# The down product of a sorted 32-sample expert MLP moved from one step to two steps behind its up and gate products

## The edit

TensorE runs the quarters of sample s and then the down product of sample s - 2. The hidden values of a sample are stored at the end of its step and loaded in the next step; they are split at the head of the step after that. The down chunks of a run are converted in its third step and not in its second, or in the first steps of the next run if the run is shorter. GpSimd loads the up and gate chunks of the next run ahead of the down chunks of this one. The last sample's hidden values take the way through DRAM like the others, into a buffer of their own, and the TensorE transposes and their identity are gone. After the last quarters three down products are left, of samples B - 3, B - 2 and B - 1.

```diff
@@ -137,6 +136,7 @@
...
         x1, hidden = [x1_0, x1_1], [hidden_0, hidden_1]
+        last_hid_t = place("last_hid_t", H, offset=xg_at)
         resid, result_0, result_1 = over(hs_at, "row_", [D, D, D])
...
@@ -270,43 +270,53 @@
...
-            def shuffle(s, n):
+            def store_turned_hidden(s, n):
...
                 sp.dma_start(hid_dram[n], hid_turned[:, :]).then_inc(hid_stored, 16)
-                sp.wait_ge(hid_lo_ready, s)
+            def load_hidden(s, n, into, used):
+                if used:
+                    sp.wait_ge(hid_lo_ready, s)
                 sp.wait_ge(hid_stored, s * 16 + 16)
...
                 for j in range(NQ):
-                    sp.dma_start(hid_t[j * QUAD:(j + 1) * QUAD, :].rearrange("b (i m) -> b i m", i=NQ), quads[j]).then_inc(hid_loaded, 16)
+                    sp.dma_start(into[j * QUAD:(j + 1) * QUAD, :].rearrange("b (i m) -> b i m", i=NQ), quads[j]).then_inc(hid_loaded, 16)
             def step(s, n, start=None, ahead_ends=False):
-                if start is None:
-                    store(s - 2, n)
+                if start is None or start >= 3:
+                    store(s - 3, 1 - n)
+                if start != 0:
+                    load_hidden(s - 1, 1 - n, hid_t, start != 1)
                 if not ahead_ends:
...
                     load_x1(s + 2, n)
-                if start != 0:
-                    sp.wait_ge(d_seeded, s)
-                load_resid(s)
-                shuffle(s, n)
+                if start == 0:
+                    load_resid(0)
+                elif start != 1:
+                    sp.wait_ge(d_seeded, s - 1)
+                    load_resid(s - 1)
+                store_turned_hidden(s, n)
...
             sp.wait_ge(nat_stored, 16 * NQ * G)
-            step(0, 0, start=0)
-            step(1, 1, start=1)
-            with sp.Fori(1, B // 2 - 1) as i:
+            for s in range(4):
+                step(s, s % 2, start=s)
+            with sp.Fori(2, B // 2 - 1) as i:
                 step(i * 2, 0)
...
             step(B - 2, 0, ahead_ends=True)
-            store(B - 3, 1)
+            step(B - 1, 1, ahead_ends=True)
             sp.wait_ge(d_seeded, B - 1)
             load_resid(B - 1)
+            load_hidden(B - 1, 1, last_hid_t, False)
+            store(B - 3, 1)
             store(B - 2, 0)
...
@@ -355,26 +360,27 @@
...
                 pool.wait_ge(raw_mid_free, MID)
-                pool.wait_ge(raw_down_free, DN)
                 pool.wait_ge(x1_loaded[1], 16)
...
                 load_bias(expert, BIAS)
-                for c in range(CHUNKS):
+                for c in range(UG):
                     load_chunk(expert, c)
-                pool.wait_ge(bias_down_loaded, 16)
-                load_bias_down(expert, BIAS)
-            with pool.Fori(2, E) as r:
+            with pool.Fori(1, E) as r:
                 with pool.If(runs > r):
+                    with pool.If(runs > r + 1):
+                        expert = entry(pool, T_EXPERT, r + 1, E - 1)
+                        wait_converted(EARLY - 1, r)
+                        pool.wait_ge(bias_loaded, r * 16 + 16)
+                        load_bias(expert, ((r + 1) % 2) * BIAS)
+                        for c in range(UG):
+                            wait_converted(c, r)
+                            load_chunk(expert, c)
                     expert = entry(pool, T_EXPERT, r, E - 1)
-                    wait_converted(EARLY - 1, r - 1)
-                    pool.wait_ge(bias_loaded, r * 16)
-                    load_bias(expert, (r % 2) * BIAS)
-                    for c in range(CHUNKS):
+                    for c in range(UG, CHUNKS):
                         wait_converted(c, r - 1)
                         load_chunk(expert, c)
                     pool.wait_ge(bias_down_loaded, r * 16)
...
@@ -473,11 +479,11 @@
...
-            def last_hidden_high(half):
-                act.wait_ge(t_done, half + 1)
-                cols = slice(half * N, (half + 1) * N)
-                nc.scalar.activation(x1_split[0][:, cols], t_ps[half][:, :], ACT.Copy).then_inc(hid_hi_ready, 1)
+            def last_hidden_high():
+                act.wait_ge(hid_loaded, B * 16 * NQ)
+                nc.scalar.activation(x1_split[0][:, :].rearrange("p (k i a) -> p i k a", k=KH, i=NQ),
+                                     last_hid_t[:, :].rearrange("p (i k a) -> p i k a", k=KH, i=NQ), ACT.Copy).then_inc(hid_hi_ready, 1)
...
@@ -514,24 +520,24 @@
...
                         with act.If(word // 4 % 2 > 0):
-                            weights_high(before - 1, s - 1, down)
+                            weights_high(before - 1, s - 2, down)
                     if ends:
...
                 word = entry(act, T_WORD, s, 255)
-                before = act.snap(entry(act, T_WORD, s - 1, 255) // 8) if start is None else None
+                before = act.snap(entry(act, T_WORD, s - 2, 255) // 8) if start is None or start >= 3 else None
                 if not last:
                     next_run = act.snap(word // 8 + word // 2 % 2)
-                if start is None:
-                    finish(s - 2, n)
+                if start is None or start >= 2:
+                    hidden_high(s - 2)
+                if start is None or start >= 3:
+                    finish(s - 3, 1 - n)
                 if start != 0:
...
                 silu(s, 0, start != 0)
-                if start != 0:
-                    hidden_high(s - 1)
-                switch(word, s, down=() if start is not None else range(UG, CHUNKS), ends=() if last else range(0, 2), before=before)
+                switch(word, s, down=() if start is not None and start < 3 else range(UG, CHUNKS), ends=() if last else range(0, 2), before=before)
                 if not last:
...
@@ -554,19 +560,25 @@
...
                 store_x1(G - 1, 1, blocks)
-            step(0, 0, start=0)
-            step(1, 1, start=1)
-            with act.Fori(1, B // 2 - 1) as i:
+            for s in range(4):
+                step(s, s % 2, start=s)
+            with act.Fori(2, B // 2 - 1) as i:
                 step(i * 2, 0)
...
             step(B - 1, 1, last=True)
-            word = entry(act, T_WORD, B - 1, 255)
-            with act.If(word % 2 > 0):
-                weights_high(word // 8 - 1, B - 1, range(UG, CHUNKS))
-            last_hidden_high(0)
-            last_hidden_high(1)
+            hidden_high(B - 2)
+            finish(B - 3, 1)
+            def last_down(s):
+                word = entry(act, T_WORD, s, 255)
+                with act.If(word % 2 > 0):
+                    weights_high(word // 8 - 1, s, range(UG, CHUNKS))
+            last_down(B - 2)
+            last_hidden_high()
             finish(B - 2, 0)
+            last_down(B - 1)
             finish(B - 1, 1)
...
@@ -645,7 +657,7 @@
...
-                then(nc.vector.scalar_tensor_tensor(shifted[:, 1:B], changed[:, 0:B - 1], 4.0, shifted[:, 1:B], ALU.mult, ALU.add))
+                then(nc.vector.scalar_tensor_tensor(shifted[:, 2:B], changed[:, 0:B - 2], 4.0, shifted[:, 2:B], ALU.mult, ALU.add))
                 then(nc.vector.tensor_copy(table[0:1, T_WORD:T_WORD + B], shifted))
...
@@ -784,13 +796,14 @@
...
-            def last_hidden_low(half):
-                dve.wait_ge(hid_hi_ready, B - 1 + (half + 1))
-                cols = slice(half * N, (half + 1) * N)
-                if half == 0:
-                    dve.wait_ge(ug_used, B * UG)
-                subtract(x1_split[1][:, cols], t_ps[half][:, :], x1_split[0][:, cols]).then_inc(hid_lo_ready, 1)
+            def last_hidden_low():
+                dve.wait_ge(hid_hi_ready, B)
+                dve.wait_ge(ug_used, B * UG)
+                by_quad = "p (k i a) -> p i k a"
+                nc.vector.tensor_tensor(x1_split[1][:, :].rearrange(by_quad, k=KH, i=NQ),
+                                        last_hid_t[:, :].rearrange("p (i k a) -> p i k a", k=KH, i=NQ),
+                                        x1_split[0][:, :].bitcast(F32).rearrange(by_quad, k=KH, i=NQ), ALU.subtract).then_inc(hid_lo_ready, 1)
...
@@ -809,7 +822,7 @@
...
                         with dve.If(word // 4 % 2 > 0):
-                            convert(before, s - 1, down)
+                            convert(before, s - 2, down)
                         with dve.Else():
...
@@ -828,48 +841,55 @@
...
                 word = entry(dve, T_WORD, s, 255)
-                before = dve.snap(entry(dve, T_WORD, s - 1, 255) // 8) if start is None else 0
+                before = dve.snap(entry(dve, T_WORD, s - 2, 255) // 8) if start is None or start >= 3 else 0
                 if start != 0:
                     switch(word, s, mid=range(EARLY, UG))
+                if start is None or start >= 2:
                     if start is None:
-                        dve.wait_ge(result_ready, s - 2)
-                    seed_down(s - 1, 1 - n, before)
+                        dve.wait_ge(result_ready, s - 3)
```

(86 more changed lines are left out.)

## What the kernel has to compute

```python
out = jnp.einsum('btc,oc->bto', x, W_base) + b_base          # x (32, 128, 512)
h = jnp.einsum('btc,erc->bter', x, As)
lora = jnp.einsum('bter,eor,be->bto', h, Bs, w)
x = x + out + lora * 2.0
expert = jnp.argmax(cond_8, axis=-1)
up = jnp.einsum('bsd,bhd->bsh', x, W_up[expert]) + b_up[expert]      # hidden width 1024
gate = jnp.einsum('bsd,bhd->bsh', x, W_gate[expert]) + b_gate[expert]
hidden = jax.nn.silu(up) * gate
x = x + jnp.einsum('bsh,bdh->bsd', hidden, W_down[expert]) + b_down[expert]
```

## Baseline

| what | before |
|---|---|
| time, median of 3 runs (range) | 731.99 us (730.06 to 737.88) |
| time of the profiled execution | 731.6 us |
| its span | 729.7 us |
| TensorE busy with matmuls | 678.0 us, 93% of the span, 2,897 matmuls |
| VectorE busy | 360.1 us, 49% |
| ScalarE busy | 297.4 us, 41% |
| mean granted TensorE clock, share of full speed | 0.974 |
| chain that ended last, by engine | PE 55%, DMA 20%, DVE 11%, issue 6%, SP queue 4%, ACT 2% |
| hidden store, 512 KB, issue to landing (median) | 2.7 us |
| hidden load, four of 128 KB, issue to landing (median) | 2.8 us each |
| SP queue's issue of the loads, longest of the first step's | 0.43 us each |

### Its profile

The page is one execution under the profiler, slowest core; times in us unless marked ns, Lnnn a source line. Parts: engine busy times, 40 slices in busy tenths (PEclk is TensorE's granted clock), DMA queues, the critical chain, the costliest instruction groups (busy, mean ns, idle before and its releaser), DMA issues.

```text
span 729.7 us, 11282 instructions
## 1 busy us (share of the span) xinstructions
PE 678.0 (93%) x2897; PEld 551.0 (76%) x2897; DVE 360.1 (49%) x494; ACT 297.4 (41%) x433; POOL 54.7 (7%) x111
## 2 busy tenths in 40 slices
PE   8996999986799998999899999899998989889998
PEld 5775888865688876887688887788876767768886
DVE  5848666641233733564332645223838375522743
ACT  5112323220435543644333635344637393523741
POOL 0000000003000201021000011000203012100000
PEclk9998999998799999999999999999999999999999
DMA  7298787459733666385633396433586859643330
GB/s 260 68 345 251 241 256 234 129 145 365 254 102 101 254 234 230 101 326 209 212 101 115 122 359 223 147 118 109 187 302 234 348 209 371 209 157 114 99 101 30
DMA packets 77554, 145.45 MB, mean 199 GB/s; under 512 B 7009, under 2 KB 42338, under 8 KB 75618
## 3 DMA queue, kind: packets, MB, share of 16 engines
q1 hardware_dynamic: 58464, 82.07, 35.2%
q0 software_dynamic: 13888, 54.53, 20.0%
q10 hardware_dynamic: 5186, 8.67, 3.4%
HBM read 103.83 MB, written 41.42 MB: 199 GB/s over the span
## 4 chain that ended last, share of the span: by engine, by line
PE 55%; DMA 20%; DVE 11%; issue 6%; SPq 4%; ACT 2%; DVEq 1%; ACTq 0%
PE bank L879 18%; PE bank L880 18%; PE bank L881 18%; DMA hid_scratch<-late 10%; DMA late<-hid_scratch 6%; DVE w_lo L663 3%; SPq L281 2%; DMA nat_scratch<-turned 2%; DVE late L776 2%; ACT hid_split L473 2%; DVE early L769 1%; DVE hid_split L783 1%; DMA l_raw<-l_w 1%; DVE xg L727 1%; SPq L234 1%
## 5 line engine op out<-in xcount | busy, mean ns | idle before, releaser
L879 PE MATMUL bank<-w_hi,x_split 128*128 128x512 f32 x520 | 205.0, 394 | 7.0 <-DVE x_split L663 7.0
L880 PE MATMUL bank<-w_lo,x_split 128*128 128x512 f32 x520 | 204.2, 393 | 0.0
L881 PE MATMUL bank<-w_hi,x_split 128*128 128x512 f32 x520 | 204.0, 392 | 0.0
L879 PE MATMUL bank<-w_hi,hid_split 128*128 128x512 f32 x248 | 100.8, 406 | 31.1 <-DVE hid_split L783 23.6
L879 PEld LDWEIGHTS bank<-w_hi,x_split 128*128 128x128 f32 x520 | 98.7, 190 | 29.2 <-issue 4.9
L769 DVE TENSOR_TENSOR early<-bank,early 128x512 f32<-128x512 f32 x64 | 44.1, 689 | 146.7 <-PE bank L881 145.9
L881 PEld LDWEIGHTS bank<-w_hi,x_split 128*128 128x128 f32 x520 | 98.8, 190 | 20.8
L880 PEld LDWEIGHTS bank<-w_lo,x_split 128*128 128x128 f32 x520 | 98.8, 190 | 20.5
L457 ACT ACTIVATE bank<-bias 128x512 f32 (+1 forms) x128 | 75.9, 594 | 67.8 <-DVE early L769 58.1
L880 PE MATMUL bank<-w_lo,hid_split 128*128 128x512 f32 x248 | 99.2, 400 | 0.0
L881 PE MATMUL bank<-w_hi,hid_split 128*128 128x512 f32 x248 | 98.8, 399 | 0.0
(11 more groups left out here) (93 smaller groups left out, 612.4 us busy)
## 6 DMA issues: line engine op xcount, KB each, us to landing
raw<-l_w POOLq DMA_DIRECT2D x42, 512.0 KB, 10.9
raw_late<-l_w POOLq DMA_DIRECT2D x42, 512.0 KB, 6.5
hid_scratch<-late SPq DMA_DIRECT2D x31, 512.0 KB, 2.7
late<-hid_scratch SPq DMA_DIRECT2D x124, 128.0 KB, 2.8
nat_scratch<-turned SPq DMA_DIRECT2D x32, 256.0 KB, 4.5
bias<-l_b POOLq DMA_DIRECT2D x8, 1024.0 KB, 6.9
row<-nat_scratch SPq DMA_DIRECT2D x32, 256.0 KB, 2.9
out<-row SPq DMA_DIRECT2D x32, 256.0 KB, 2.1
```

The source lines that it names most:

```text
L879: nc.tensor.matmul(dst, still_hi, moving_hi, start=first and not onto, stop=False, skip_group_check=onto)
L880: nc.tensor.matmul(dst, still_hi, moving_lo, start=False, stop=False, skip_group_check=onto)
L881: return nc.tensor.matmul(dst, still_lo, moving_hi, start=False, stop=last, skip_group_check=onto)
```

## A guess before measuring

TensorE was taken as the bound; about 42 us of waits and low clock won, plus 0.9 for transposes, less some 4 idle and perhaps 2 low-clock at the end, net about 36: 696 us, range 687 to 711.

## On the chip

The edit saved 3.8% of the run time.

| what | before | after |
|---|---|---|
| time, median | 731.02 us | 703.98 us (702.59 to 704.99) |
| ratio, 95% interval | | 0.9617 [0.9545, 0.969] |
| span of the profiled execution | 729.7 us | 702.2 us |
| TensorE busy | 678.0 us | 671.2 us |
| span not busy with matmuls | 51.7 us | 31.0 us |

The before column's median is of four runs, the three of the first table and one more. The changed kernel is about 27 us faster. Of the 27.5 us between the two spans, 20.7 are less idle time of TensorE and 6.8 are less busy time for nearly the same matmuls.

The account below looks back on a forecast made before the run.

Parts of the forecast that it names:

- The clock behind the waits: TensorE's granted clock drops behind waits, losing about 11 us together; most of that should come back.
- The first down product: Its wait for split hidden values, 11.3 us and the longest, should go, as they get some 16 us of slack.
- The waits for down weights: TensorE's 7.5 us in 6 waits should mostly go, since VectorE reaches the down conversions before the down product wants them.
- the way to slower: Hidden split heading ScalarE's and VectorE's step delays middle conversions and seeds at run switches, ending near 743 us; slower 0.02.
- The 6.6: In the slower case, us of each of the other six waits once doubled, at the run switches.
- The end: After the down product of sample B - 3, some 4 us idle and perhaps 2 at a low clock given back.
- The last sample's round trip through DRAM: At the end, estimated at 11 us, covered by two down products of 5.3 and the idle gap.
- the hidden waits: TensorE's waits for split hidden values in the down products, 23.6 us in 7, should go.
- The quarters' waits for their split input: Quarters' waits that follow a late VectorE should shrink by a few us.

## Looking back

### Why the prediction was right on the direction and 8 us too hopeful on the size

**The main cause.** Before the change TensorE stood still in the down product of each weight burst until the hidden values had come back from DRAM and were split: 23.6 us in 7 waits. With the down product two steps behind the quarters, 2.5 us in one wait were left. That is 21.1 of the 27.5 us by which the span fell. Two runs show that it is the lag, with the later conversions that belong to it, and not the order of the loads. The changed kernel with its old order of weight loads put back took 699.9 us, no slower than the changed kernel with 704.0; the kernel before with the new order of weight loads alone took 758.4 us, 27 us slower. Storing the hidden values twice, the second time when the first had landed, cost the kernel before 57.5 us and the changed one about 25, where no wait for split hidden values was left. The transfers did not become faster: their median from issue to landing stayed at 2.8 to 2.9 us and the longest went from 10.8 to 14.6.

**The clock behind the waits.** The prediction said that TensorE ran at a low clock for a while after such a wait and lost 11 us so, and that most would come back, against 2 us lost anew at the end. Busy time fell by 6.8 us, of which the eight transposes that are gone are at most 0.9, so some 6 came back net. At the end eight matmuls started 0.43 us after one another and not 0.23, a loss of about 1.6 us, so some 7.5 of the 11 came back and the end cost what was said. The low clock follows the waits that stayed: it stands behind the 3.99 us of idle time at the end, the stretch of the first wait had a granted clock of 0.91, and the one with the short runs 0.84. That last one is partly chance. In a second profile of the changed kernel the same wait of 3.0 us for down weights left the clock at 1.00 in the stretches from 520 to 600 us, and before the change one of 2.76 us, at 291 us, did too. So pricing every wait with a drop of the clock is too much. The Trainium skill, on its page "TensorE: Matmul & The Clock Gate", section "Part 1: The HAM clock gate", says that the array has two rates, 1.2 and 2.4 GHz, and that it is how busy TensorE has just been that picks between them. By that rule the trace agrees: the two spacings are a factor of 1.9 apart, and in the two profiles the slower one is seen only behind idle time.

**The first down product.** The prediction gave the hidden values a whole step more, some 16 us, and set that against the longest wait of 11.3 us. This step failed: 2.5 us of wait were left. The second step of the kernel has no down product to fill it, so the first one was moved back by four quarters only, 48 matmuls or about 10.7 us. The store and the load also took 1.5 us longer together in the same burst. They stand on the chain that ended last (start us, us, what), first before the change, then after:

```profile
164.85 7.78 DMA hid_scratch<-late
...
174.01 10.76 DMA late<-hid_scratch
```

```profile
163.21 8.61 DMA hid_scratch<-late
...
173.16 11.38 DMA late<-hid_scratch
```

**The waits for down weights.** The prediction said that VectorE would reach the down conversions ahead of TensorE, so that most of 7.5 us would go. In runs of three samples or more they did go. Ahead of the end 4.9 us in 2 were left, both where a run has two samples: there the third step of one run is the first of the next, and VectorE has seven chunks to convert in one step. In the first of these steps it finished the three middle chunks at 535.1 us and began the down chunks at 539.1, and TensorE waited 3.0 us. That reading is from the trace; no run took the collision away.

**A wait that the prediction did not have.** TensorE waited 4.6 us in 5 for VectorE to pass the place in a step where down weights are converted, with none to convert there. In the case read, VectorE had stood at the head of the step until the load of the residual landed (issued at 239.7 us, landed by 252.5, so about 12.8 us), and had everything else of the step behind it. With the old order of weight loads these waits were not there. With VectorE's seeding of the down bank, which needs the residual, moved behind its first turn of the hidden values, they went too, but 5.1 us of waits for the bank itself came instead, 2.8 of them in place of the first wait for hidden values, and the time fell by only 2.3 us. This is the shape of the way to slower that the prediction named, a late VectorE at the run switch, with another cause and about 1 us each time instead of 6.6. The 6.6 rests on a loose reading: the six later waits for hidden values were 12.3 us, about 2 each, and only with the 7.5 us for down weights added are they 3.3 each, which doubled is 6.6. The Trainium skill, on its page "DMA: Bandwidth & Descriptors", section "Issuing engines are not separate DMA queues", says that transfers issued by SyncE and GpSimd run interleaved on the same 16 DMA engines. By that rule the trace agrees: while GpSimd's burst ran, the 256 KB residual that SyncE had issued took about 12.8 us, against a median of 3.0 for such loads.

**The end.** The prediction gave it 4 us of idle time, since one hidden buffer is used again and the last run's first down chunk is converted only then. The trace has 3.99 us, by just those operations, and a low clock behind it. The last sample's round trip through DRAM was covered, as forecast: no wait for it shows.

**The sum.** The prediction expected about 36 us in all. Of its parts, the hidden waits gave 21.1 where 23.6 were expected; the down weights 2.6, without the end, where most of 7.5 was; the clock about 7.5 where most of 11 was; and 4.6 us of new waits were in no term. The quarters' waits for their split input fell by 3.2 us, from 7.0 to 3.8, about as said, and the end took back its 4 us of idle time and about 1.6 at a low clock. Another 2.5 us came from the first stage, which the change does not touch. They were in no term either, and without this luck the miss would be larger.

### What to carry to other kernels

Where an engine waits for a round trip that a burst of other transfers stretches, count the slack by the work that stands in between at that very place, the first and the last pass above all, and not by the length of a usual step. List both ends of every single buffer on the round trip: the lag moved the reader out of the way here, and with the store doubled the next thing to bind was the writer, which waits for the store. A load order that suits the new schedule should be timed alone with the new schedule and alone with the old: here it cost 27 us with the old and gained nothing with the new, where the kernel without it was even about 4 us faster, measured on another chip.

### What had not been expected of the hardware

A small transfer issued into a burst of weight loads can take several times its usual time: 256 KB took about 12.8 us in the changed kernel, and a 512 KB store took 14.5 us in the changed kernel with two stores, against medians of 3.0 and 2.6. The same store, issued again when the first had landed, took 2.6 us there, but 7.0 in the first burst.

The same wait of 3.0 us was followed by a low clock in one execution (0.84 in its stretch) and not in another (1.00).
